# Joining the trips of a four-stream attention and feed-forward stage: the second group's last feed-forward beside the first group's next attention

## Time and profile before

| what | value |
|---|---|
| time, median of 3 runs | 6203.22 us (6202.81 to 6204.76) |
| the profiled execution's own time | 6205.73 us |
| its span in the profile | 6204.0 us |
| TensorE (PE) busy | 5210.1 us, 84% |
| VectorE (DVE) busy | 3734.1 us, 60% |
| ScalarE (ACT) busy | 2449.3 us, 39% |
| GpSimd (POOL) busy | 1013.6 us, 16% |
| mean granted TensorE clock | 0.887 |

### The profile page before, as it was taken

How to read it: one execution, slowest core, us unless ns; L and a number is a source line. 1 busy time by engine, 2 the same in 40 slices (tenths; PEclk the granted TensorE clock), 3 DMA queues, 4 the chain that set the end, 5 groups by cost and what they waited for, 6 DMA issues and landing times. The chain is left out here.

```text
span 6204.0 us, 69725 instructions
## 1 busy us (share of the span) xinstructions
PE 5210.1 (84%) x22604; PEld 2979.1 (48%) x22652; DVE 3734.1 (60%) x7639; ACT 2449.3 (39%) x4187; POOL 1013.6 (16%) x1443
## 2 busy tenths in 40 slices
PE   7989898987888888669896987956678999997998
PEld 4544454454444444536554544532345555553554
DVE  5656565654545545431598888978954444555766
ACT  4656565622444444224352543512233443432221
POOL 2222222212121221201121221200011000000000
PEclk8989898978999999679797987967788999998999
DMA  1000000000000000000100001010000000000000
GB/s 48 1 1 1 1 1 1 1 1 4 0 0 0 0 0 0 31 2 0 32 15 24 19 13 30 15 37 25 16 10 10 0 0 0 0 0 12 0 0 27
DMA packets 88119, 58.53 MB, mean 9 GB/s; under 512 B 77936, under 2 KB 78320, under 8 KB 87024
## 3 DMA queue, kind: packets, MB, share of 16 engines
q1 hardware_dynamic: 87920, 56.15, 3.0%
HBM read 34.61 MB, written 21.50 MB: 9 GB/s over the span
## 5 line engine op out<-in xcount | busy, mean ns | idle before, releaser
L1775 PE MATMUL l1e_ps<-l1e_hg,l1f_w 128*128 128x512 f32 x1152 | 517.1, 592 | 0.0
L1704 ACT ACTIVATE l1e_hg<-l1e_ps,l1f_w 128x512 f32<-128x512 f32 x576 | 378.1, 689 | 39.5 <-PE l1e_ps L213 31.7
L1693 POOL TENSOR_TENSOR x<-x,l1e_wy 128x512 f32<-128x512 f32 x144 | 219.9, 1527 | 1006.8 <-DVE l1e_wy L1738 932.1
L1775 PEld LDWEIGHTS l1e_ps<-l1e_hg,l1f_w 128*128 128x128 f32 x1152 | 218.5, 190 | 220.8 <-issue 208.7
L211 PE MATMUL l1e_ps<-l1e_n_high,l1f_w_high 128*128 128x512 f32 x576 | 252.7, 439 | 76.1 <-DVE l1e_n_rest L1722 51.6
L517 POOL TENSOR_TENSOR l0a_ga<-l0a_ga,l0a_y 128x512 f32<-128x512 f32 x128 | 169.2, 1322 | 797.8 <-ACT l0a_ga L430 659.2
L2570 PE MATMUL l3a_ps<-l3a_qe,l3a_key 128*128 128x512 f32 x512 | 264.9, 599 | 16.5 <-ACT l3a_negT L2394 16.5
L979 DVE TENSOR_REDUCE l1a_mx<-l1a_ps 128x2 f32<-128x512 f32 (+1 forms) x384 | 232.3, 678 | 73.6 <-PE l1a_ps L1083 73.6
L360 PE MATMUL l0a_ps<-l0a_y,l0a_w 128*128 128x512 f32 x512 | 240.4, 615 | 17.4 <-ACT l0a_h L426 14.2
L2397 ACT ACTIVATE l3a_probs<-l3a_ps 128x512 f32<-128x512 f32 x256 | 152.8, 597 | 208.1 <-PE l3a_ps L2573 208.1
L1738 DVE SCALAR_TENSOR_TENSOR l1e_wy<-l1e_ps,l1f_w,l1e_gs 128x512 f32<-128x512 f32 x128 | 95.6, 747 | 230.2 <-PE l1e_ps L1775 222.1
(11 more groups left out here) (524 smaller groups left out, 11824.0 us busy)
## 6 DMA issues: line engine op xcount, KB each, us to landing
x<-in_x SPq DMA_DIRECT2D x1, 4096.0 KB, 12.1
l2a_v_scratch<-l2p_v SPq DMA_DIRECT2D x16, 256.0 KB, 2.3
l2a_q_scratch<-l2p_q SPq DMA_DIRECT2D x16, 256.0 KB, 2.5
l2a_k_scratch<-l2p_k SPq DMA_DIRECT2D x16, 256.0 KB, 3.2
l2o_o<-l2a_o_scratch SPq DMA_DIRECT2D x16, 256.0 KB, 3.2
out_xt<-x SPq DMA_DIRECT2D x1, 4096.0 KB, 11.1
l0a_w<-in_l_attention SPq DMA_DIRECT2D x1, 3098.0 KB, 10.0
l2r_k<-l2a_k_scratch SPq DMA_DIRECT2D x96, 32.0 KB, 1.8
```

Source lines behind the costliest of these rows:

```text
L1693: nc.gpsimd.tensor_tensor(xs, xs, wy[:, n % 2, :], ALU.add).then_inc(summed, 1)
L1704: nc.scalar.activation(hg[:, n % 2, j, :], bank[j][:, :], ACT.Gelu_apprx_tanh, bias=b1[:, e, j:j + 1]).then_inc(hg_ready, 1)
L1775: mm = nc.tensor.matmul(bank[4 + n % 2][:, :], w2[:, e, j, :], hg[:, n % 2, j, :], start=j == 0, stop=j == FT - 1)
```

```diff
@@ -227,21 +227,29 @@
 
     first, second = GROUPS
     norms = lambda group, n: [(s, n) for s in group]
-    plan = [("norm", norms(first, 0) + norms(second, 0))]
-    for i in range(NB):
-        plan.append(("work", (first, i), (second, i - 1) if i else None))
-        plan.append(("norm", (norms(second, 2 * i) if i else []) + norms(first, 2 * i + 1)))
-        plan.append(("work", (second, i), (first, i)))
-        plan.append(("norm", norms(first, 2 * i + 2) + norms(second, 2 * i + 1)))
-    plan.append(("work", None, (second, NB - 1)))
-    plan.append(("norm", norms(second, 2 * NB)))
-
-    norm_at = {sn: m for m, sn in enumerate(sn for what in plan if what[0] == "norm" for sn in what[1])}
-    att_at = {si: m for m, si in enumerate((s, what[1][1]) for what in plan if what[0] == "work" and what[1]
-                                           for s in what[1][0])}
-    ff_at = {si: m for m, si in enumerate((s, what[2][1]) for what in plan if what[0] == "work" and what[2]
-                                          for s in what[2][0])}
-    NORMS, SUMS, BLOCKS = len(norm_at), len(norm_at) - ST, len(att_at)
+    LAST = 2 * NB
+
+    def phases(prev):
+        for i in range(NB):
+            yield (first, i), ((second, i - 1) if i else (second, NB - 1) if prev else None)
+            yield [*(norms(second, 2 * i) if i else norms(second, LAST) if prev else []), *norms(first, 2 * i + 1)]
+            yield (second, i), (first, i)
+            yield norms(first, 2 * i + 2) + norms(second, 2 * i + 1)
+
+    order = []
+    for n, what in enumerate(phases(True)):
+        if n % 2:
+            order += what
+        elif what[0][1] == 0:
+            order += norms(what[0][0], 0)
...
     with Stage(nc, "l0a") as st:
 
         ncol = w_dram.shape[1]
@@ -303,10 +311,18 @@
 
 
             def normed(trip, s, n):
+                if n == LAST and s in second:
+                    ahead = 0 if isinstance(trip, int) and trip == TRIPS - 1 else len(first)
+                    return (trip + 1) * NORMS + norm_at[s, n] - len(first) + ahead + 1
+                if isinstance(trip, int) and trip == 0 and n == 0 and s in first:
+                    return norm_at[s, n] + 3
                 return trip * NORMS + norm_at[s, n] + 1
 
             def summed(trip, s, n):
-                return trip * SUMS + norm_at[s, n] - ST + 1
+                return trip * SUMS + sum_at[s, n] + 1
+
+            def begun(trip):
+                return isinstance(trip, int) and trip == 0
 
             def attended(trip, s, i):
                 return trip * BLOCKS + att_at[s, i] + 1
@@ -321,15 +337,23 @@
 
             @block.tensor
             def _(pe):
-                def norm(trip, which):
-                    for s, n in which:
-                        if n:
-                            pe.wait_ge(t_ready, summed(trip, s, n))
-                        norm_pe_mean(nc, k, ns, ga[s][:, :] if n else chunk_at(x, trip * ST + s), bank[s][0][:, :])
-                    for s, n in which:
-                        norm_pe_var(nc, pe, k, ns, normed(trip, s, n), sq[s][:, :], bank[s][1][:, :])
-                    for s, n in which:
-                        norm_pe_spread(nc, pe, k, ns, normed(trip, s, n), rstd[s][:, :], bank[s][0][:, :])
+                def mean(trip, s, n):
+                    if n:
+                        pe.wait_ge(t_ready, summed(trip, s, n))
+                    elif not begun(trip):
+                        pe.wait_ge(ns.normed_ready, normed(trip - 1, s, LAST))
+                    norm_pe_mean(nc, k, ns, ga[s][:, :] if n else chunk_at(x, trip * ST + s), bank[s][0][:, :])
+
+                def variance(trip, s, n):
+                    norm_pe_var(nc, pe, k, ns, normed(trip, s, n), sq[s][:, :], bank[s][1][:, :])
+
+                def spread(trip, s, n):
+                    norm_pe_spread(nc, pe, k, ns, normed(trip, s, n), rstd[s][:, :], bank[s][0][:, :])
+
+                def norm(which):
+                    for step in (mean, variance, spread):
+                        for trip, s, n in which:
+                            step(trip, s, n)
 
                 def qk(trip, group, i):
                     for s in group:
@@ -368,36 +392,54 @@
                                                   start=j == 0, stop=j == HT - 1)
                         mm.then_inc(f_ready, 1)
 
-                with pe.Fori(0, NCH // ST) as trip:
-
-                    pe.wait_ge(done, trip * ST + 1)
-                    for m, (what, *of) in enumerate(plan):
-                        if m == 1:
+                def work(trip, att, ff, ff_trip):
+                    begins = [(trip, s, 0) for s in att[0]] if att and att[1] == 0 else []
+                    for at in begins:
+                        mean(*at)
+                    if att and not begins:
+                        qk(trip, *att)
+                    if ff:
+                        inner(ff_trip, *ff, 0)
+                    for at in begins:
+                        variance(*at)
+                    for at in begins:
+                        spread(*at)
+                    if begins:
+                        if begun(trip):
                             pe.wait_ge(loaded, 16)
-                        if what == "norm":
-                            norm(trip, *of)
-                            continue
-                        att, ff = of
-                        if att:
-                            qk(trip, *att)
-                        if ff:
-                            inner(trip, *ff, 0)
-                        if att:
-                            values(trip, *att)
-                        if ff:
-                            inner(trip, *ff, 1)
-                            outer(trip, *ff)
-                        if att:
-                            project(trip, *att)
+                        qk(trip, *att)
+                    if att:
+                        values(trip, *att)
+                    if ff:
+                        inner(ff_trip, *ff, 1)
+                        outer(ff_trip, *ff)
+                    if att:
+                        project(trip, *att)
+
+                def body(trip):
+                    for n, what in enumerate(phases(not begun(trip))):
+                        if n % 2:
+                            norm([(trip - (n == 1 and s in second), s, m) for s, m in what])
+                        else:
+                            work(trip, *what, trip - (n == 0))
+
+                body(0)
+                with pe.Fori(1, TRIPS) as trip:
+                    body(trip)
+                work(TRIPS, None, (second, NB - 1), TRIPS - 1)
+                norm([(TRIPS - 1, s, LAST) for s in second])
 
             @block.scalar
             def _(act):
-                def norm(trip, which):
-                    for s, n in which:
-                        norm_act_square(nc, act, ns, normed(trip, s, n), cen[s][:, :], sq[s][:, :])
-                    for s, n in which:
+                def square(trip, s, n):
+                    norm_act_square(nc, act, ns, normed(trip, s, n), cen[s][:, :], sq[s][:, :])
+
+                def shift(which):
+                    for trip, s, n in which:
                         i, bias = (n - 1) // 2, "c1" if n % 2 else "c2"
                         act.wait_ge(ns.normed_ready, normed(trip, s, n))
+                        if n == 0 and not begun(trip):
+                            act.wait_ge(done, (trip - 1) * ST + s + 1)
                         nc.scalar.activation(y[s][:, :], cen[s][:, :], ACT.Identity,
                                              bias=wt(bias, i) if n else 0.0).then_inc(y_ready, 1)
 
@@ -418,43 +460,68 @@
                         act.wait_ge(gelu1, n)
                         nc.scalar.activation(ga[s][:, :], den[s][:, :], ACT.Gelu_apprx_tanh).then_inc(a_ready, 1)
 
...
-                with act.Fori(0, NCH // ST) as trip:
-                    for m, (what, *of) in enumerate(plan):
-                        if m == 1:
-                            act.wait_ge(loaded, 16)
-                        if what == "norm":
-                            norm(trip, *of)
-                            continue
-                        att, ff = of
-                        if att:
-                            exponentials(trip, *att)
-                        if ff:
-                            feed_gelus(trip, *ff)
-                        if att:
-                            attention_gelus(trip, *att)
+                def work(trip, att, ff, ff_trip):
+                    begins = [(trip, s, 0) for s in att[0]] if att and att[1] == 0 else []
+                    for at in begins:
+                        square(*at)
+                    if begins and ff:
+                        feed_gelus(ff_trip, *ff, 0)
+                    shift(begins)
+                    if begins and begun(trip):
+                        act.wait_ge(loaded, 16)
+                    if att:
+                        exponentials(trip, *att)
```

(131 more changed lines are left out.)

## The result

The changed kernel takes 6161.42 us (median of 4 runs, 6159.41 to 6162.86) against 6203.99 us for the kernel before beside it (4 runs, 6202.81 to 6205.05): the ratio is 0.9929, with a 95% interval of 0.9913 to 0.9944, or 42.6 us less. That is faster, as forecast, but lies outside the range of 6108 to 6153 us: 73 us less were forecast.

What follows compares the result with a forecast made beforehand. The prediction took an unfilled chain from engine to engine as the bound where the change acts. Three joins at 24.5 us each, 73.5 us in all, with nothing from the first trip, took 6203 to about 6130 us, range 6108 to 6153.

Steps and rivals of the forecast that it cites:

- the joined cycle: After each trip's end: 10 us norm, 19.7 us attention with the feed-forward beside it, 11.5 us to next work; 41.2 us.
- What bounds it: Where the change acts, a chain from engine to engine that nothing fills sets the time, not TensorE or one engine alone.
- What a join gives: At each of three turns between trips, 107.9 us become two cycles of 83.4 us together: 24.5 us less, 73.5 in all.
- The norm ahead of the attention: In each new cycle, a norm of two streams takes 10 us, estimated from 14.0 us for four; only TensorE's share hidden.
- The attention beside a feed-forward: In each new cycle, attention takes 19.7 us from query matmuls to last projection, and the feed-forward fits beside it.
- The way from the last projection to the next cycle: At the end of each new cycle, 11.5 us pass until the next work.
- the stretches that they replaced: At each trip's end in the kernel before: 73.7 us plus the ordinary cycle behind, 34.2 us, 107.9 us together.
- The loop's turn: At each join, the loop's turn adds about 1 us to the two new cycles, making 83.4 us.
- The rest of each trip: Between the joined stretches, the forecast's sum holds no term for any change.
- The first trip gains and loses nothing: In the first trip, the first norm gets shorter by what the second cycle gets longer: no gain.
- Written-out code priced at nothing: The written-out first trip adds code, priced at nothing.
- The clock at 0.67 through the new cycles: Rival: waits keep TensorE's clock at 0.67, two cycles take 119 us instead of 107.9, kernel about 6236 us; slower at 0.03.

## Why the prediction was right in direction and wrong in size

The forecast was 6130 us, within 6108 to 6153 us, and 6161.4 us were measured. Two steps of its sum failed: the joined cycle (two groups at work, with a norm of two streams ahead of the attention) was priced at 41.2 us and took 43.8 to 45.5, and the splitting of the first norm in the first trip was priced at nothing and cost 9.6 us.

The main cause of the 42.6 us gained: the join puts the second group's last feed-forward beside the first group's next attention, where each had stood alone with TensorE waiting. With the join undone and all else of the change kept the kernel took 6226.7 us, against 6161.4 us with it: the join is worth 65 us. By the traces of these two kernels the stretch over each of the three turns from trip to trip is 24.0, 23.7 and 24.0 us shorter with the join; the two profiled executions differ by 73 us in all, more than the medians. The change's other part works against it. Splitting the norm n = 0 of four streams into two norms of two, each ahead of its group's first attention, made the kernel slower by itself: those 6226.7 us are 24.4 us above the 6202.3 us of the kernel before beside it, a ratio of 1.0044 with an interval of 1.003 to 1.0058. That kernel no longer has TensorE's wait for GpSimd's additions, 3.86 us at each turn before, but at two of the turns a gap of 3.06 and 3.21 us at the loop's jump stands in its place.

**What bounds it: right.** The prediction said that a chain from engine to engine, not an engine's work, fills the end of a trip. All engines are within 0.3% as busy as before (TensorE 5213 us against 5210), and the time fell.

**What a join gives, 24.5 us each: 22.7 us by the traces at the first, 16.9 and 15.3 us at the others.** Even at the first the number is close in part by luck: the two joined cycles took 5.5 us more than their price, and 3.6 us came back from errors the other way: the replaced stretch was longer than assumed, the turn cost nothing there, and the rest of the trip was 0.5 us shorter. The terms:

- The norm ahead of the attention was put at 10 us and takes 9.8 and 10.1 us at the first join, 9.7 to 12.2 us at the others.
- The attention beside a feed-forward was put at the 19.7 us that it takes alone. It takes 21.6 us at the first join, up to 22.3 us at the third. VectorE's and GpSimd's rows of the first joined cycle show where most of that comes from:

```profile
335.64 1.39 POOL L587 TENSOR_TENSOR l0a_ga<-l0a_ga,l0a_y 128x512 f32<-128x512 f32 x1 [15.91 <-ACT l0a_ga L473]
...
336.22 0.95 DVE L549 TENSOR_SCALAR l0a_den<-l0a_qq,l0a_ksum 128x256 f32<-128x256 f32 x1
...
340.59 1.26 POOL L587 TENSOR_TENSOR l0a_ga<-l0a_ga,l0a_y 128x512 f32<-128x512 f32 x1 [0.26 <-ACT l0a_ga L461]
340.60 1.93 DVE L556 SCALAR_TENSOR_TENSOR l0a_vv<-l0a_qq,l0a_kv,l0a_junk 128x256 f32<-128x256 f32 x2
```

  Both VectorE rows begin while a GpSimd addition runs. In the lone attention of the kernel before, where none runs, the same two rows read:

```profile
359.42 0.35 DVE L482 TENSOR_SCALAR l0a_den<-l0a_qq,l0a_ksum 128x256 f32<-128x256 f32 x1
363.19 0.88 DVE L489 SCALAR_TENSOR_TENSOR l0a_vv<-l0a_qq,l0a_kv,l0a_junk 128x256 f32<-128x256 f32 x2
```

  So 1.65 of the 1.9 us are here; the rest is a later start of the exponentials. GpSimd's additions belong to the feed-forward that was put beside the attention. No kernel was run with them elsewhere, but the trace of the changed kernel compares many such rows (20 to 1220 us). The pair of multiplies took 0.88 us in all 33 cases without an addition beside it, and 1.70 to 1.94 us in all 17 that began while one ran. The row of 0.35 us took 0.35 us in all 103 cases without one, in the 18 that had begun ahead of it too, and 0.95 to 1.03 us in the 7 that began behind it. The Trainium skill, page "SBUF — State Buffer", section "Who interferes with whom", says that a VectorE instruction with two inputs in SBUF contends with a GpSimd instruction that reads SBUF, and that the ports they share are an exclusive lock. The pair of multiplies, which read two tiles from SBUF, agrees: it began 10 ns behind GpSimd and took 1.05 us longer, beside an addition of 1.26 us. The first row reads one tile and is told here by its rows alone.
- The way from the last projection to the next cycle was put at the 11.5 us of a norm of two streams; with the other group's norm joined to it, it is 12.4 us at the first join.
- So the two joined cycles take 87.9 us at the first join, 89.3 and 89.4 us at the others, against 82.4 in the sum: 19.4 us too little over the six. Against it, the stretches that they replaced were 110.1, 110.0 and 107.9 us long, where the sum had 107.9: at the first two the cycle behind a lone attention was slower (36.4 us) than the 34.2 us that I took from mid-trip. That gives back 4.3 us.
- The loop's turn was put at 1 us for each join. TensorE shows no gap at the first, which is entered from written-out code, and gaps of 2.96 and 2.25 us at the others, 2.2 us more than the 3 us in all; with the loop written out these gaps went. Before, the jump hid behind TensorE's wait for GpSimd's four additions (3.86 us). It was not the join that took this wait away: with the join undone and the norms left at their new places the gaps are there too, 3.06 and 3.21 us.
- The rest of each trip, between the joined stretches, was taken as unchanged. Without the gaps it took 205.3, 205.0 and 205.2 us in the changed kernel and 205.8, 204.0 and 204.3 us in the kernel before, 1.5 us more in sum. Single mid-trip cycles vary between 32.7 and 34.7 us in the trace, and why is open.

Together these terms make the 18.7 us by which the joins fell short.

**The first trip gains and loses nothing: wrong, a term of 9.6 us put at nothing.** I let the shorter first norm pay for the longer second cycle. It loses 9.6 us: four norms in one go take 14.0 us, as their steps overlap, while the norm of two takes 9.9 us at the start and 10.9 us more ahead of the second group's attention, 6.8 us more together. The other 2.8 us lie in the rest of the two cycles behind these norms (33.1 and 35.2 us for 31.2 and 34.3); why is not shown. With all four put back at the start of trip 0 the stretch shrank by 11.2 us and the kernel took 6152.4 us, with the written-out code unchanged. The norm is split in the other trips as well: with the join undone, the 24 us above are what the split costs over all four trips, beside what the turns gain and lose.

**Written-out code priced at nothing: right.** The run with all four norms at the start of the written-out trip shows its first 78 us slightly shorter (77.9 us) than the loop's first trip before (79.5 us), and with all trips written out the next stage began 6.3 us earlier.

**The clock at 0.67 through the new cycles, 6236 us: did not happen.** In the first join the windows show 1.00 and 0.83. Behind the loop's jump the window from 600 to 620 us shows 0.71, and the norm there took 12.2 us instead of 9.8, so something of it appears at one place.

In sum, by the traces: 73.5 us forecast, 9.6 lost in the first trip, 18.7 less at the joins, 3.1 more in the last trip, 5.0 lost in the stages behind, which are untouched and took 4925 to 4937 us in the profiled executions of the kernels of this study: 43.3 us, and the spans differ by 43.2.

Two of my later expectations missed as well. Leaving out the six norms of the joined cycles gave 27 us, not 57: what took their place waited in ScalarE's queue, and the attention behind got longer. And putting the norm ahead of the inner matmuls instead of around them left the time at 6161.1 us, since the norm got 2.2 us shorter, more than the 1 us I had allowed, and the attention 3.4 us longer; the six joined cycles made 267.4 us against 266.6. So the weaving of the norm with the inner matmuls is worth nothing here.

## What to carry to other kernels

When work is moved off a common start to where it is needed, count its latency again at each new place: steps of four streams that run together cost one chain, split in two they cost two. When two pieces of work are laid side by side, take the length of the longer one from a place in the trace where it already has company, not from where it runs alone. And when a wait at a loop's turn is taken away, look at what it had been hiding; the jump itself may be next.

## What the runs showed of the hardware

- A jump back of the loop left TensorE idle for 2.96 and 2.25 us with nothing to wait for but issue, and the granted clock of the window around the first was 0.71. Written out, both gaps went. With the join undone they were 3.06 and 3.21 us.
- VectorE's multiply of two SBUF tiles took 1.93 us for two instead of 0.88 us beside a GpSimd addition that began 10 ns ahead of it. In the changed stage 33 such pairs without an addition took 0.88 us each, and 17 that began while one ran took 1.70 to 1.94 us.
- Stages that no edit touched took between 4925 and 4937 us in the profiled executions, a spread larger than what the loop's jump costs, so that this cost is read from the trace and not from the total.
